# A graph attention kernel: edge stage reordered, selections compared in transposed form, scores in 32-column tiles

**Profiler page.** One profiled execution on the slowest core, in us unless ns is written; L12 is line 12 of the kernel. 1 busy time (PEld: TensorE's weight loads), 2 busy tenths in 40 slices (PEclk: granted clock), 3 DMA queues, 4 the chain that ended last, 5 costly groups with the idle time before them and its releaser, 6 DMA issues. The chain is left out here.

```text
span 5805.1 us, 149506 instructions
## 1 busy us (share of the span) xinstructions
PE 4490.6 (77%) x39753; PEld 3815.6 (66%) x39753; DVE 4149.5 (71%) x16990; ACT 1704.6 (29%) x3302; POOL 3409.6 (59%) x3463
## 2 busy tenths in 40 slices
PE   3677778877777777787867777777777777777777
PEld 2566666666666666675656666666666666666655
DVE  7677777777777777776766677777777777777778
ACT  1223322232222222222323222232222232222233
POOL 1666666666666666662347666666666666666421
PEclk9888888888888888888988888888888888888889
DMA  3211111111111111110011111111111111111111
GB/s 107 61 47 46 46 46 45 45 47 46 46 47 46 47 46 46 46 47 21 19 31 52 45 47 46 47 46 46 47 46 46 47 46 46 46 46 47 36 44 51
DMA packets 190113, 269.39 MB, mean 46 GB/s; under 512 B 73102, under 2 KB 132123, under 8 KB 189659
## 3 DMA queue, kind: packets, MB, share of 16 engines
q0 software_dynamic: 108912, 226.44, 15.0%
q1 hardware_dynamic: 80748, 38.94, 2.5%
HBM read 244.96 MB, written 20.14 MB: 46 GB/s over the span
## 5 line engine op out<-in xcount | busy, mean ns | idle before, releaser
L509 POOL DMA_INDIRECT work<-xl_table,work x3328 | 3200.3, 962 | 1732.1 <-issue 872.9
L563 PE MATMUL e_o<-work 128*128 128x132 f32 x6656 | 1245.3, 344 | 610.1 <-DVE work L804 603.2
L563 PEld LDWEIGHTS e_o<-work 128*128 128x128 f32 x6656 | 1073.3, 243 | 735.6 <-DVE sums L798 524.5
L812 DVE TENSOR_TENSOR sums<-sums,e_o 128x132 f32 x3328 | 964.8, 290 | 510.9 <-PE e_o L563 469.0
L541 PE MATMUL e_z<-work,xr 128*128 128x128 bf16 x9984 | 1159.9, 227 | 0.2
L550 PE MATMUL e_scores<-work,att 128*64 128x128 f32 x6656 | 1110.7, 319 | 2.6 <-issue 2.6
L651 ACT ACTIVATE work<-e_z 128x512 f32<-128x512 f32 x832 | 495.0, 595 | 1870.0 <-PE e_z L541 1823.1
L541 PEld LDWEIGHTS e_z<-work,xr 128*128 x9984 | 930.8, 101 | 122.7 <-issue 1.1
L539 PE MATMUL e_z<-ident,work 128*128 128x128 f32 x3328 | 965.1, 290 | 6.2 <-DMA work<-xl_table,work 3.3
L550 PEld LDWEIGHTS e_scores<-work,att 128*64 128x64 f32 x6656 | 876.9, 161 | 118.7 <-issue 55.1
L712 DVE TENSOR_SCALAR work<-iota_row,dloc 128x128 bf16<-128x128 bf16 x3328 | 863.5, 277 | 10.8 <-issue 8.1
(11 more groups left out here) (126 smaller groups left out, 3952.9 us busy)
## 6 DMA issues: line engine op xcount, KB each, us to landing
work<-xl_table,work POOLq DMA_INDIRECT x3328, 2.5
work<-flag_rows SPq DMA_DIRECT2D x1040, 8.0 KB
work<-in_xT SPq DMA_DIRECT2D x14, 448.0 KB, 4.0
xl_table<-work POOLq DMA_DIRECT2D x14, 448.0 KB, 4.0
xl_table<-work SPq DMA_DIRECT2D x14, 448.0 KB, 3.0
work<-in_x SPq DMA_DIRECT2D x14, 448.0 KB, 4.6
out<-work SPq DMA_DIRECT2D x14, 448.0 KB, 3.2
work<-tile_offsets SPq DMA_DIRECT2D x208, 0.1 KB
```

The costliest lines, as they stand in the source:

```text
L509: nc.gpsimd.indirect_dma_start(out=xg[b][:, s, 0:D], out_offset=None, in_=xl_table, in_offset=bass.IndirectOffsetOnAxis(ap=idx[b][:, s:s + ...
L563: i = nc.tensor.matmul(o_ps[(b * (G // 2) + p) % 3][:, (s % 2) * W:(s % 2 + 1) * W], sel32[:, s, :], xg[b][:, s, :], start=True, stop=True)
L812: nc.vector.tensor_tensor(to, to, o_ps[(c * (G // 2) + s // 2) % 3][:, (s % 2) * W:(s % 2 + 1) * W], ALU.add).then_inc(folded, 1)
```

**Starting point.**

| what | value |
|---|---|
| median of 3 runs | 5802.34 us (5799.35 to 5807.89) |
| profiled execution, its own time | 5806.81 us |
| its span in the profile | 5805.1 us |
| mean granted TensorE clock | 0.864 of full |
| PE / PEld busy | 4490.6 us (77%) / 3815.6 us (66%) |
| DVE busy | 4149.5 us (71%) |
| POOL busy | 3409.6 us (59%) |
| ACT busy | 1704.6 us (29%) |
| DMA, mean over the span | 46 GB/s |

**Task.**

```python
def gatv2(x, src, dst, wl, bl, wr, br, att, bias):
    xl = (x @ wl + bl).reshape(N, H, C)
    xr = (x @ wr + br).reshape(N, H, C)
    e = jax.nn.leaky_relu(xl[src] + xr[dst], NEG_SLOPE)
    alpha = jnp.einsum('ehc,hc->eh', e, att)
    amax = jax.ops.segment_max(alpha, dst, num_segments=N)
    ex = jnp.exp(alpha - amax[dst])
    denom = jax.ops.segment_sum(ex, dst, num_segments=N)
    a = ex / (denom[dst] + 1e-16)
    msg = xl[src] * a[:, :, None]
    out = jax.ops.segment_sum(msg, dst, num_segments=N)
    return out.reshape(N, H * C) + bias
```

**Patch.** The selection is now made transposed: a transfer spreads the destination numbers of 16 steps over all partitions, and VectorE compares 1,024 columns at a time with the partition's own number; TensorE turns that into the edge-by-node form, and ScalarE keeps it as float32 straight from PSUM (its upper half serves as bfloat16 for "seen"). VectorE weights four steps an instruction. All z work of a group is in that group's own turn of the loop. The scores of a step go to one of four 32-row parts of PSUM, with a 32-column stationary operand instead of one of 64 columns; scan, last scores and their transposes take all 128 partitions. The leaky relu is as before. Cut to its core:

```diff
             def load(g, r, b):
+                wait(sp, mx_picked, g - 2)
+                sp.dma_start(selT[b].rearrange("p s e -> p (s e)"),
+                             node_rows[bass.ds(g * G, G), :].rearrange("s e -> (s e)").partition_broadcast(P)
+                             ).then_inc(nodes_in[b], 16)
...
             def turn_sel(g, b, half):
-                    i = nc.tensor.transpose(t_ps[:, k * P:(k + 1) * P], sel[b][:, half * (G // 2) + k, :],
+                    i = nc.tensor.transpose(t_ps[:, k * P:(k + 1) * P], selT[b][:, half * (G // 2) + k, :],
                                             ident16[:, :])
...
             def score(g, q):
-                    s = q * Q + k
-                    i = nc.tensor.matmul(score_ps[0:G * H, 0:P],
-                                         m["att"][:, G - 1 - s:G - 1 - s + G * H], z[q % 2][:, k * P:(k + 1) * P],
-                                         start=(s == 0), stop=(s == G - 1))
+                    i = nc.tensor.matmul(score_ps[32 * k:32 * (k + 1), 0:P],
+                                         m["att"][:, ATT - Q * R - R * q:ATT - R * q],
+                                         z[q % 2][:, k * P:(k + 1) * P], start=(q == 0), stop=(q == NQ - 1))
...
             def body(g, r, b, new=True, old=True, ahead=True):      # TensorE
                 if new:
-                    tiles = load_tiles(g, r, b, 1)
+                    tiles = load_tiles(g, r, b)
+                    sum_z(g, r, b, 0, tiles)
+                    sum_z(g, r, b, 1, tiles)
                 if old:
                     pe.wait_ge(last_split, h + 1)
...
                 if new:
+                    score(g, 0)
                     sum_z(g, r, b, 2, tiles)
                     score(g, 1)
-                if ahead:
-                    turn_sel(g1, b1, 0)
+                    turn_sel(g, b, 0)
...
                 if new:
                     sum_z(g, r, b, 3, tiles)
-                if ahead:
-                    tiles = load_tiles(g1, r1, b1, 0)
-
+                    score(g, 2)
+                    turn_sel(g, b, 1)
                 for p in range(G // 2):
                     if old:
                         weigh(h, c, p)
-                    if new and p == 1:
-                        score(g, 2)
-                    if ahead and p == 4:
-                        sum_z(g1, r1, b1, 0, tiles)
-                    if new and p == 5:
+                    if new and p == 3:
                         score(g, 3)
-                if ahead:
-                    sum_z(g1, r1, b1, 1, tiles)
                 if new:
                     pe.wait_ge(last_made, g + 1)
...
-                if ahead:
-                    turn_sel(g1, b1, 1)
-                    pe.wait_ge(scores_kept, g + 1)
-                    score(g1, 0)
...
-            def keep_selT(g, b, half):
...
-            def widen_sel(g, b, q):
...
+            def keep_sel(g, b, half):
+                wait(act, summed, (g - 2) * (G // 2))
+                act.wait_ge(sel_turned, g * 2 + (half + 1))
+                nc.scalar.copy(sel32[b][:, half * (G // 2):(half + 1) * (G // 2), :],
+                               t_ps[:, :].rearrange("p (s n) -> p s n", n=P)).then_inc(sel32_made, 1)
...
-            def build_sel(g, b, s):
-                nc.vector.tensor_scalar(sel[b][:, s, :], m["iota_row"][:, :],
-                                        m["dloc"][:, bass.ds(g * G + s, 1)], None, ALU.is_equal).then_inc(sel_built, 1)
+            def make_selT(g, r, b, half):
+                if half == 0:
+                    dve.wait_ge(nodes_in[b], r * 16 + 16)
+                rows = selT[b][:, half * (G // 2):(half + 1) * (G // 2), :]
+                nc.vector.tensor_scalar(rows, rows, m["node"][:, 0:1], None, ALU.is_equal).then_inc(selT_made, 1)
...
-                def weight_messages(s):
-                    x3 = xg[c][:, s, 0:D].rearrange("p (h c) -> p h c", h=H)
-                    nc.vector.tensor_tensor(x3, x3, xg[c][:, s, D:W].unsqueeze(2).to_broadcast([P, H, C]),
+                def weight_messages(q):
+                    part = xg[c][:, q * Q:(q + 1) * Q, :]
+                    x4 = part[:, :, 0:D].rearrange("p s (h c) -> p s h c", h=H)
+                    nc.vector.tensor_tensor(x4, x4, part[:, :, D:W].unsqueeze(3).to_broadcast([P, Q, H, C]),
                                             ALU.mult).then_inc(messages, 1)
...
                 if old:
-                    for s in range(LEAD):
-                        weight_messages(s)
+                    weight_messages(0)
+                if new:
+                    rectify(g, 3)
+                if old:
+                    weight_messages(1)
                     settle()
-                if new:
-                    rectify(g, 3)
                 for s in range(G):
                     if old:
                         fold(s)
-                        if s + LEAD < G:
-                            weight_messages(s + LEAD)
+                        if s in (1, 4):
+                            weight_messages(2 if s == 1 else 3)
```

More of the change, by code:

```diff
@@ L49 @@
 SLOT = G + 1
+R = 8
+ATT = 2 * Q * R - R
 BT = 7
@@ L179, in _ @@
                          flags.rearrange("p (k f) -> p k f", k=SB)).then_inc(flags_out, 16)
-            sp.wait_ge(flags_out, 32)
+            sp.dma_start(node_rows.rearrange("(k p) e -> p k e", p=P),
+                         nodes.rearrange("p (k e) -> p k e", k=SB)).then_inc(flags_out, 16)
+            sp.wait_ge(flags_out, 48)
         @block.gpsimd
@@ L410, in pb @@
             return ctx.enter_context(nc.psum_tensor(f"e{layer}_{name}", [P, 512], F32))
+        FIVE = H + 1
         area = Area(m["work"])
         xg = [area.take(G * W).rearrange("p (s w) -> p s w", s=G) for _ in range(RING)]
-        sel = [area.take(G * P, BF16).rearrange("p (s n) -> p s n", s=G) for _ in range(RING)]
         selT = [area.take(G * P, BF16).rearrange("p (s e) -> p s e", s=G) for _ in range(RING)]
-        sel32 = area.take(G * P).rearrange("p (s n) -> p s n", s=G)
+        sel32 = [area.take(G * P).rearrange("p (s n) -> p s n", s=G) for _ in range(RING)]
         flags = [area.take(2 * P, BF16) for _ in range(RING)]
@@ L422, in edges @@
         running = area.take(P)
-        last = area.take(P)
+        last = running
         last3 = area.take(G * 3 * (H + 1), BF16)
-        lrest = area.take(G * (H + 1))
-        seen = area.take(G * (H + 1))
-        absent = area.take(G)
+        lrest = seen = area.take(G * FIVE)
+        rest = mx = area.take(H * G)
+        absent = rest[:, 0:G]
         found = area.take(H * SLOT)
@@ L440, in edges @@
         o_ps = [pb("o0"), pb("o1"), pb("o2")]
[L441 to L444, removed]
+        scoresT_ps = small_ps[:, 0:P].rearrange("p (k q r) -> p q k r", k=Q, q=NQ)[:, :, :, 0:H]
+        lastT_ps = small_ps[:, P:2 * P].rearrange("p (k q r) -> p q k r", k=Q, q=NQ)[:, :, :, 0:FIVE]
+        seen_ps = small_ps[:, 2 * P:2 * P + G * 3 * FIVE]
+        mx_ps = small_ps[:, 2 * P:2 * P + G * 3 * H]
         gathered = [[sem(f"gathered{b}_{q}") for q in range(NQ)] for b in range(RING)]
@@ L448, in edges @@
         idx_ready = sem("idx_ready")
-        sel_built, selT_turned, selT_made = sem("sel_built"), sem("selT_turned"), sem("selT_made")
-        z_summed, z_scaled, z_rect, z_scored = sem("z_summed"), sem("z_scaled"), sem("z_rect"), sem("z_scored")
+        nodes_in = [sem(f"nodes_in{b}") for b in range(RING)]
+        selT_made, sel_turned, sel32_made = sem("selT_made"), sem("sel_turned"), sem("sel32_made")
+        z_summed, z_scaled, z_rect, scored = sem("z_summed"), sem("z_scaled"), sem("z_rect"), sem("scored")
         scores_kept, last_made, last_turned = sem("scores_kept"), sem("last_made"), sem("last_turned")
-        last_split, sel32_made = sem("last_split"), sem("sel32_made")
+        last_split = sem("last_split")
         found_made, mx_made, mx_picked, chain = sem("found_made"), sem("mx_made"), sem("mx_picked"), sem("chain")
@@ L488, in load @@
             def load(g, r, b):
+                wait(sp, mx_picked, g - 2)
+                sp.dma_start(selT[b].rearrange("p s e -> p (s e)"),
+                             node_rows[bass.ds(g * G, G), :].rearrange("s e -> (s e)").partition_broadcast(P)
+                             ).then_inc(nodes_in[b], 16)
                 wait(sp, folded, g * FOLDS + (1 - 3) * FOLDS)
-                for k in range(H + 1):
-                    sp.dma_start(flags[b][k * G:(k + 1) * G, :],
-                                 flag_rows[bass.ds(g * G, G), :]).then_inc(control[b], 16)
+                for k in range(Q):
+                    sp.dma_start(flags[b][32 * k:32 * (k + 1), :],
+                                 flag_rows[bass.ds(g * G, G), :].rearrange("(q k) f -> k q f", k=Q)[k].unsqueeze(1)
+                                 .to_broadcast([NQ, R, 2 * P])).then_inc(control[b], 16)
                 sp.dma_start(offs[b][0:1, :].rearrange("p (w s) -> p w s", w=2),
@@ L519, in _ @@
```

(156 more changed lines are left out.)

71 lines of the change are left out of this document (33 added, 38 removed).

**Effect.** The edit cost 15.9% of the run time.

The changed kernel took 6723.93 us (median of 4 runs, 6723.08 to 6725.66) beside 5800.85 us of the kernel before: a ratio of 1.159, 95% interval 1.157 to 1.161. That is 923 us, or 4.4 us for each of the 208 groups. The profiled execution spans 6723.9 us, at a mean granted clock of 0.811 (before 0.864).

A forecast was written before the change was run, and what follows sets the result against it. No engine full, a ring through VectorE and TensorE was taken to set 24.0 us a group; saving 1.9 us gives 22.1 us, 395 us less over 208 groups: about 5,400 us, range 5,120 to 5,680.

The forecast's parts named there:

- a ring through VectorE and TensorE: Edge stage: the two engines waiting on each other, neither full, were said to set the period of 24.0 us a group.
- a period 1.9 us shorter: Edge stage: of 3.2 us leaving VectorE, 1.9 us were counted on the ring, giving a period of 22.1 us.
- TensorE's waits for VectorE before: Edge stage, kernel before: TensorE stands 2.8 us a group for the weighted messages and 1.5 us for the last scores' split.
- z work put under the split of the last scores: Edge loop's new order: z work done during that split should hide TensorE's 1.5 us wait.
- VectorE loses at least 3.2 us a group: Selection builds (4.4 us) and weightings (4.6 us) become wider instructions, taken as 2.9 us and 2.9 us.
- the scores may overlap in column tiles: Score matmuls, 5.4 us of TensorE a group, may overlap in four column tiles; little was counted for it.
- The way to a slower kernel: Nothing prepared for the next group: TensorE's waits double, adding 4.3 us; period 25.1 us, about 6,030 us; slower given 0.10.
- The gathers' floor of 20.2 us a group: GpSimd's 16 gathers of 0.96 us, about 0.3 us between them: the period cannot fall below 20.2 us.

**Why the prediction was wrong.**

**Main cause, shown: loads of tile offsets into registers, which the new order put one after another on the path that sets the pace.** Each turn of the edge loop, one a group, loads 16 offsets on TensorE (3.80 us after the change, twice 1.93 us before) and 17 on VectorE (3.83 us in both kernels). Before, only VectorE's stood by themselves, 3.0 us a turn, and TensorE's mostly ran beside what VectorE was doing. After, TensorE stands 4.3 us before its first z sum and VectorE 3.2 us before the reduction of "seen": 4.5 us a turn more, where the change cost 4.4. With VectorE's 17 loads alone moved to where it waits for z, beside TensorE's own, the changed kernel went from 6723.9 to 5808.5 us, the time of the kernel before. With all loads replaced by constants the changed kernel fell by 1,584 us and the kernel before by 744 us: 840 of the 923 us lost. For the 79 us that are left the longer gathers of the changed kernel are enough (0.994 us and not 0.961 us each, 3,328 times).

What each engine's loads cost is not split cleanly. VectorE's loads back in their old place alone gave 6421.1 us, 303 us less; constants on TensorE alone gave 5734.2 us, 990 us less. Without loads both kernels run at the pace of the gathers, so a cost or gain of the order that is smaller than the room below that pace would not show.

**The step that failed: that, as no engine is full, a ring through VectorE and TensorE sets the pace, with VectorE's operations and TensorE's waits for them as its terms.** A ring it was, but the sum had no term for the loads: 7.6 us a turn of queue time that no engine counts as busy. It forecast a period 1.9 us shorter; it became 4.4 us longer. TensorE's waits for VectorE before (1.5 and 2.8 us a group) were read as waits for results alone. The first mostly was one: it is still 1.2 us a group with no loads. The second was not: the weighted messages came late because VectorE had stood at its own loads, and with no loads it fell to 0.4 us a group (20.8 us in the 49 groups from 1,200 to 2,200 us). A row of the kernel before tells it: VectorE stood 148.7 us in 49 places for "issue" ahead of the mx reduction, 3.0 us each.

**That z work put under the split of the last scores hides TensorE's 1.5 us wait for it: false.** The z sums need the 16 offsets first. In one turn of the trace the split had ended 2.0 us before the first z sum began, and TensorE's first z sum waited 4.3 us a turn. With constants in the place of TensorE's loads the time fell by 990 us.

**That VectorE loses at least 3.2 us a group: right, but not seen in the time.** The 16 builds of 276 ns became two comparisons of 478 ns, the 16 weightings of 286 ns four of 684 ns, 5.3 us less by the rows' means. But VectorE was then busy 15.6 us of a turn of 28.6 us (656.56 and 1,200 us over 42 groups): the amount of its work did not set the pace. How much of the 5.3 us lay on the ring (1.9 of 3.2 us were counted) no run shows; with VectorE's loads moved, the changed kernel was as fast as the kernel before and no faster.

**That the scores may overlap in column tiles: right.** Eight records of the four score matmuls of a quarter took 0.42 us together at full clock, where the kernel before took 1.09 us; the first four start within 0.02 us, where they started 0.11 us and more apart. The Trainium skill's page "TensorEngine Tiling (Array Packing)", section "Key Properties", says that tiles work independently of each other; this trace agrees.

**The way to a slower kernel had the wrong size, and a total that came near by luck.** It had TensorE's two waits for VectorE double, 4.3 us a turn, less the 3.2 us saved: 6,030 us against the 6,724 measured. TensorE's standing did about double, from 4.3 to 9.0 us a turn (4.3 before the first z sum, 4.7 before the transpose of the scores). But the loads made it, not results that came late for want of prepared work. The clock added to it: after each of the two stands in one turn of the trace TensorE worked at 0.50 of its clock, four steps of z in 2.1 us and not 1.2.

**The gathers' floor of 20.2 us a group: right for the kernel before.** Without loads it ran on it, with gathers in GpSimd back to back; the changed kernel without loads ran at 20.8 us a group, as its gathers took 0.994 and not 0.961 us each.

**What to carry to other kernels.**

Before reordering a loop, list what each engine's queue does that no busy time counts, register loads above all, and write beside each load which longer work of another engine covers it. A load belongs where its engine waits for something anyway (moving VectorE's 17 to such a place brought 915 us; back in the place of the kernel before, where nothing covers them either, 303 us). Cut in two, TensorE's 16 stood as long in two places, and VectorE's loads had meanwhile become the later ones: 102 us. A wait put down to an engine that had finished earlier, or to "issue", is the sign to look for the queue's own records.

**What the runs showed of the hardware.**

Loading registers from on-chip memory took 0.24 us a register on TensorE (3.80 us for 16, 1.93 us for 8) and 0.225 us on VectorE (3.83 us for 17). The Trainium skill's page "Runtime: NRT & Kernel Launch", section "Instruction fetch mechanics", gives about 200 ns a register even in bulk for the loads of a launch's preamble; the loads here, inside a kernel's loop, lie within a quarter of that.

A stand of TensorE cost more here than its length: four steps of z took 2.1 us behind it, at half the clock, and not 1.2 us. Taking away a stand of 4.3 us (TensorE's loads) gave 4.8 us a turn, and VectorE's of 3.2 us gave 4.4 us, with the granted clock over the steady stretch going from 0.80 to 0.85 and 0.84.

Gathers took 0.994 us each in the changed kernel and 0.961 us in the kernel before when nothing else held them; why, no run tells.
